# Odd pairs of a state-space scan: drives and half weighings on GpSimd, all sums on TensorE

## Chip, cores and metric

One Trainium2 chip, 8 cores. Each batch of four is computed by two cores; each core returns 256 of the 512 tokens. The metric is device time in microseconds, that of the slowest core, as the median over runs. Engines: PE is TensorE, DVE is VectorE, ACT is ScalarE, POOL is GpSimd, SP issues the DMAs.

## The reference

A decoder block on x of shape (4, 512, 128): a Mamba layer, then causal self-attention and cross-attention, then eight experts of which each token takes one. Only the Mamba layer is touched:

```python
dt = softplus(dt @ W_dt + b_dt); A = -exp(A_log)
def step(h, inp):                       # 512 tokens in order
    dt_t, B_t, C_t, x_t = inp
    dA = exp(dt_t[..., None] * A)       # 256 channels x 16 states
    h = dA * h + dt_t[..., None] * B_t[:, None, :] * x_t[..., None]
    return h, sum(h * C_t[:, None, :], axis=-1)
y = (ys + xc * Dp) * silu(z);  x = x + y @ W_out
```

## The kernel before

The 512 tokens form two chunks of 256 (c = 0, 1); the 16 states form eight pairs (p). One step of the scan stage is one (c, p) of the list `order`: 128 partitions hold channels, and the free dimension is two channel tiles x two states x 256 tokens, 1024 elements.

For each step four things are made. **Decays** dA: ScalarE, `decays` (L626), four exponentials, ring of three. **Drive** dt*B*x: TensorE multiplies u = dt*x, transposed in `uT`, with diagonal matrices of B values into two PSUM banks (`drive`, L1176, matmuls on L1193); GpSimd makes two of a step's four diagonals (`diagonal`, L497, product on L502) and ScalarE two (L643). In chunk 1 a small matmul (L1198) adds what chunk 0 left (`carried`, made by GpSimd's `carry_state`, L522). **C rows**: TensorE spreads two rows of C over all partitions into a PSUM bank (`spread_c`, L1201). Then VectorE scans (`scan`, L863, instruction on L868, dA from SBUF and the drive from PSUM, result `hs`) and weighs (`weigh`, L873, L885: hs times the C rows into the ring `wy` of three).

**Sums.** The 16 weighed states of a chunk are added in PSUM bank 5 by TensorE with an identity (`sum_states`, L1213; 512 columns for each state) or on GpSimd into `ysum` (`add_states`, L506, L520), which TensorE adds last (`add_pool_sum`). `PE_SUMS` says which: of an even pair the first state, of pair 7 both.

Each engine runs its own written-out order and waits on semaphores. VectorE: `scan(next)`, then `weigh(s)`. TensorE at step s: `spread_c(next)`, which waits until VectorE has weighed s, then `drive` three steps ahead, then the sum of s; `add_dp`, `turn_u(1)`, `project_out(0)`, `turn_xn(0)` and `project_kv(0)` stand between. `keep_busy` puts filler matmuls in (L1103). GpSimd at step s: diagonals three ahead, a share of the constants (`late_constants`, L463: memsets and the two pick matrices for attention), the additions, the carries. VectorE makes dt and u of both chunks (`steps_dt`, L846 to L860) and splits B and C into bf16 parts (`bc_parts`, L833). Behind the sum of a chunk come `gate_y` (L889), `project_out` and `residual1` (L896), then the norm `attn_xn`. SP queues the load of the expert weights behind `pad_row`, the last of GpSimd's constants.

## Time and profile before

| | us |
|---|---|
| median of 3 runs (lowest, highest) | 214.38 (213.52, 215.12) |
| the profiled execution's own time | 213.58 |
| its span on the slowest core (core 1) | 211.5 |
| spans of all cores | 209.0 to 211.5 |
| busy in the span: PE, DVE, ACT, POOL | 189.7, 129.5, 113.2, 50.8 |

Granted TensorE clock: 0.982 to 0.992 of 2.4 GHz on all cores. In the rows, a line of a timeline is: start in us, length in us, engine, line of the program, operation, output<-input with shapes, count, and in brackets the idle time before it with what ended it. fp32 matmuls are recorded as two instructions each.

### The profile page before, as it was taken

What the parts mean: (1) busy time and instruction counts of PE and PEld (TensorE: products, weight loads), DVE (VectorE), ACT (ScalarE), POOL (GpSimd) and SP (SyncE); (2) the same over time, 40 slices, a digit from 0 to 9 for tenths busy, and PEclk for the clock granted to TensorE, in tenths of its full rate; (3) what the DMA queues carried; (4) which work ended last, traced back from release to release, by engine and by line L of the source; (5) the groups of instructions that cost most, each with busy time, mean ns of one, the idle gap of its engine ahead of it and who ended that gap; (6) DMA issues with size and microseconds to landing.
All of it is one profiled execution on the core that took longest, in us unless ns stands there. A gap on an engine that the chain in (4) does not pass through costs nothing.

```text
span 211.5 us, 3449 instructions; the slowest of 8 cores (209.0 to 211.5 us)
## 1 busy us (share of the span) xinstructions
PE 189.7 (90%) x1250; PEld 123.9 (59%) x1250; DVE 129.5 (61%) x240; ACT 113.2 (54%) x249; POOL 50.8 (24%) x93
## 2 busy tenths in 40 slices
PE   7899957997699997897998999988899889999994
PEld 2545745655576875445664555534344455799994
DVE  2786798999958999964678974111693235211112
ACT  3579996396636441005785757832435731635350
POOL 6002414999993662700400000000000000000000
PEclk9999996999979999999999999999999999999999
DMA  4730000000004990145200000000000000000000
GB/s 86 185 138 0 3 3 0 0 2 0 0 3 163 291 335 7 32 56 51 55 19 1 1 4 1 3 0 0 3 2 2 3 0 3 0 0 0 3 2 25
DMA packets 5561, 7.84 MB, mean 37 GB/s; under 512 B 2255, under 2 KB 5161, under 8 KB 5161
## 3 DMA queue, kind: packets, MB, share of 16 engines
q1 hardware_dynamic: 5545, 7.63, 14.3%
q8 instruction: 10, 0.16, 0.3%
q14 instruction: 6, 0.05, 0.1%
HBM read 6.36 MB, written 0.13 MB: 31 GB/s over the span
## 4 chain that ended last, share of the span: by engine, by line
PE 58%; DVE 22%; POOL 6%; ACT 6%; issue 5%; DMA 1%; DVEq 0%; POOLq 0%; ACTq 0%
PE ps L1193 7%; PE ps L1564 7%; PE ps L1557 7%; DVE hs L868 6%; PE ps L1103 5%; DVE wy L885 3%; DVE negm L996 3%; PE ps L1339 3%; PE ps L1408 3%; PE ps L1223 3%; POOL ysum L520 2%; PE ps L1394 2%; PE ps L1365 2%; PE ps L1416 2%; DMA x_tok<-in_x 1%
## 5 line engine op out<-in xcount | busy, mean ns | idle before, releaser
L1193 PE MATMUL ps<-diag,uT 128*128 128x256 f32 x128 | 37.6, 423 | 2.9 <-POOL diag L502 2.9
L868 DVE TENSOR_TENSOR_SCAN hs<-dA,ps 128x1024 f32<-128x1024 f32 x16 | 36.5, 2283 | 5.6 <-PE ps L1193 5.4
L633 ACT ACTIVATE dA<-dts,a_neg 128x255 f32<-128x255 f32 x64 | 27.1, 494 | 10.0 <-DVE hs L868 10.0
L1103 PE MATMUL ps<-busy 128*128 128x512 bf16 x97 | 27.2, 405 | 1.2 <-DVE dA L816 1.2
L1193 PEld LDWEIGHTS ps<-diag,uT 128*128 128x128 f32 x128 | 23.6, 204 | 7.3 <-POOL diag L502 3.8
L520 POOL TENSOR_TENSOR ysum<-ysum,wy 128x512 f32<-128x512 f32 x16 | 20.4, 1272 | 9.7 <-DVE wy L885 8.8
L996 DVE TENSOR_REDUCE negm<-ps 128x1 f32<-128x384 f32 (+1 forms) x32 | 18.6, 619 | 4.1 <-PE ps L1366 3.9
L798 ACT ACTIVATE wy<-ps,cols 128x256 f32<-128x256 f32 x32 | 13.1, 469 | 13.0 <-PE ps L1564 11.3
L885 DVE TENSOR_TENSOR wy<-hs,ps 128x1024 f32<-128x1024 f32 x16 | 19.1, 1197 | 0.0
L756 ACT ACTIVATE hs<-ps 128x896 f32<-128x896 f32 x16 | 14.6, 915 | 7.1 <-PE ps L1396 7.0
L1564 PEld LDWEIGHTS ps<-w,wy 128*128 128x128 f32 x128 | 16.3, 192 | 0.8 <-issue 0.2
L1089 DVE SCALAR_TENSOR_TENSOR late<-ps,wte,late 128x128 f32<-128x128 f32 x16 | 4.9, 347 | 19.2 <-PE ps L1564 19.2
L1564 PE MATMUL ps<-w,wy 128*128 128x128 f32 x128 | 16.5, 276 | 0.0
L1103 PEld LDWEIGHTS ps<-busy 128*128 128x128 bf16 x97 | 9.4, 102 | 11.6 <-issue 4.1
L1557 PE MATMUL ps<-late,w 128*128 128x256 f32 x64 | 16.1, 382 | 0.0
L502 POOL TENSOR_TENSOR diag<-ident,bt 128x256 f32<-128x256 f32 x16 | 10.2, 641 | 24.7 <-ACT bt L608 14.8
L1014 DVE COPY spa<-ps 128x256 f32<-128x256 f32 x8 | 3.4, 425 | 15.8 <-PE ps L1514 9.3
L649 ACT ACTIVATE diag<-ident,bt 128x128 f32<-128x128 f32 x32 | 10.9, 388 | 2.9 <-PE ps L1193 2.8
L1210 PE MATMUL ps<-bcs,select 96*128 96x256 bf16 x32 | 6.1, 272 | 6.6 <-DVE wy L885 6.6
L1223 PE MATMUL ps<-wy,ident 128*128 128x512 f32 x22 | 11.5, 610 | 0.4 <-DVE wy L885 0.4
L1557 PEld LDWEIGHTS ps<-late,w 128*128 128x128 f32 x64 | 11.2, 191 | 1.1
L1365 PE MATMUL ps<-k_stack,q_stack 89*128 89x384 bf16 (+1 forms) x32 | 10.3, 356 | 0.4 <-DVE negm L996 0.2
(231 smaller groups left out, 299.3 us busy)
## 6 DMA issues: line engine op xcount, KB each, us to landing
w<-in_w SPq DMA_DIRECT2D x2, 2048.0 KB
mats<-in_mats SPq DMA_DIRECT2D x1, 1028.0 KB, 8.0
k_stack<-parts_k SPq DMA_DIRECT2D x11, 64.0 KB
k_stack<-parts_k SPq DMA_DIRECT2D x9, 38.5 KB
x_tok<-in_x SPq DMA_DIRECT2D x2, 128.0 KB, 2.9
w_in<-in_w_in SPq DMA_DIRECT2D x2, 128.0 KB, 3.2
rows<-in_rows SPq DMA_DIRECT2D x1, 196.0 KB, 7.9
out_x<-late SPq DMA_DIRECT2D x2, 64.0 KB, 1.6
```

The source lines that it names most:

```text
L520: pool_summed.by(pool.tensor_tensor(ysum[:, :, :], so_far, new, ALU.add), (c, p, n))
L633: last = nc.scalar.activation(dA[:, order.index((c, p)) % DA_RING, d, n, 1:CH], dts[:, c, d, 1:CH], ACT.Exp, scale=a_neg[:, d, 2 * p + n:2 ...
L756: probs.by(nc.scalar.activation(pth[:, h % PT_RING, :], psf[:, at:at + CAUSAL], ACT.Exp, scale=SCALE), h)
L868: last = nc.vector.tensor_tensor_scan(hs[:, p, :, :, :].rearrange("p d n t -> p (d n t)"), dA[:, k % DA_RING, :, :, :].rearrange("p d n t ...
L885: weighed.by(nc.vector.tensor_tensor(wy[:, k % W_RING, :, :, :].rearrange("p d n t -> p d (n t)"), hs[:, p, :, :, :].rearrange("p d n t -> ...
L996: s_max.by(nc.vector.tensor_reduce(negm[:, h // GH, i, h % GH:h % GH + 1], ps[:, n % MAX_RING, 0:CH + P * (i + 1)].unsqueeze(1), AX.X, ALU ...
L1103: mm(ps[:, bank, :], busy[:, 0:P], busy[:, :], start=True, stop=True)
L1193: last = mm(bank[:, :, tile(t)], uT[:, c, t, tile(d)], diag[:, k % DIAG_RING, 2 * t:2 * t + 2, :].rearrange("p n t -> p (n t)"), start=Tru ...
L1223: last = mm(two(ps[:, 5, :]), ident[:, :], wy[:, order.index((c, p)) % W_RING, :, n, :], start=(p == 0 and n == 0), stop=(p == PAIRS - 1 a ...
L1365: mm(ps[:, n % MAX_RING, 0:w], q_stack[0:KMAX, h, tile(i)], k_stack[0:KMAX, h, 0:w], start=True, stop=False)
L1557: up_ps.by(mm(ps[:, n // 2 % 4, chunk(n % 2)], w1[:, e, tile(f)], fxnT[:, :], start=True, stop=True), (e, f))
L1564: last = mm(ps[:, 4 + e % 2, tile(t)], h1[:, (e * FC + f) % H1_RING, tile(t)], w2[:, e, f, :], start=(f == 0), stop=(f == FC - 1))
```

## The change

Steps 1, 3, 5, ... of `order` (odd pairs, eight in all) no longer get their drive from TensorE. TensorE spreads the two B rows over all partitions (`spread_b`, five steps ahead), ScalarE copies them into the place of the states (`b_rows_copy`), and GpSimd multiplies them by u, once for each channel tile (`drive`), in chunk 1 also adding the carried value to the first token. The scan then reads dA and the drive from SBUF, in place. Of seven odd pairs VectorE weighs only the first state, and GpSimd the second (`weigh_second`), with the C row that ScalarE has copied into SBUF (`c_row_copy`). TensorE adds all 32 states (`sum_states`, `sum_second`); GpSimd's additions and VectorE's last one are gone, and the last pair is weighed in two halves. Chunk 1's dt and u are made by ScalarE (relu) and GpSimd (`second_steps`), chunk 0's `attn_xn` by GpSimd. GpSimd's memsets all run once the first norm is done (`wide_constants`), so the expert weights load earlier. On TensorE `turn_u(1)`, `project_out(0)`, `turn_xn(0)` and `project_kv(0)` each come a step later, and five fillers stand before the sums of steps 13 and 14; `gate_y(0)` on VectorE comes a step earlier, `values(0)` later. Diagonals are made for even pairs alone.

```diff
+B_AHEAD = 5
...
+        c_bank = lambda c, p: 0 if (c, p) == order[-1] else 4
+        by_pool = lambda c, p: order.index((c, p)) % 2 == 1
+        drive_bank = lambda c, p: DT * (order.index((c, p)) // 2 % DRIVE_RING)
+        b_bank = lambda c, p: 4 if (c, p) == order[1] else DT * ((order.index((c, p)) - B_AHEAD) // 2 % DRIVE_RING)
+        diag_at = lambda c, p: order.index((c, p)) // 2 % DIAG_RING
...
+            def wide_constants():
+                pool.wait_ge(m_xn.sem, m_xn.at((1, CT - 1)))
+                one(pool.memset(words(k2_stack[:, :, :]), 0.0), "k2")
...
+            def drive(c, p):
+                pool.wait_ge(b_sb.sem, b_sb.at((c, p)))
+                if c == 0:
+                    pool.wait_ge(dt_sb.sem, dt_sb.at((0, "u")))
+                else:
+                    pool.wait_ge(dt1_sb.sem, dt1_sb.at("u"))
+                b_rows = hs[:, p, 1, :, :]
+                times = lambda d: u[:, c, d, :].unsqueeze(1).to_broadcast([P, 2, CH])
+                pool_drive.by(pool.tensor_tensor(hs[:, p, 0, :, :], b_rows, times(0), ALU.mult), ((c, p), 1))
+                pool.wait_ge(pool_drive.sem, pool_drive.at(((c, p), 1)))
+                pool_drive.by(pool.tensor_tensor(b_rows, b_rows, times(1), ALU.mult), ((c, p), 2))
+                if c:
+                    pool.wait_ge(pool_drive.sem, pool_drive.at(((c, p), 2)))
+                    pool.wait_ge(carry.sem, carry.at(p))
+                    pool_drive.by(pool.tensor_tensor(hs[:, p, :, :, 0], hs[:, p, :, :, 0], carried[:, p, :, :], ALU.add), ((c, p), "carried"))
+
+            def weigh_second(c, p):
+                k = order.index((c, p))
+                pool.wait_ge(c_row_sb.sem, c_row_sb.at((c, p)))
+                pool.wait_ge(scanned.sem, scanned.at((c, p)))
+                if back(c, p, W_RING):
+                    pool.wait_ge(pe_summed.sem, pe_summed.at(back(c, p, W_RING)))
+                pool_weighed.by(pool.tensor_tensor(wy[:, k % W_RING, :, 1, :], hs[:, p, :, 1, :],
+                                                   c_row[:, c_row_at(c, p), :].unsqueeze(1).to_broadcast([P, DT, CH]), ALU.mult), (c, p))
+
+            def second_steps():
+                pool.wait_ge(relu1.sem, relu1.at(DT - 1))
+                pool.wait_ge(soft.sem, soft.at((1, "ln")))
+                dt1_sb.by(pool.tensor_tensor(dts[:, 1, :, :], dts[:, 1, :, :], spa[:, :, :], ALU.add), "dt")
+                pool.wait_ge(dt1_sb.sem, dt1_sb.at("dt"))
+                pool.wait_ge(silu.sem, silu.at(("x", 1, 1)))
+                dt1_sb.by(pool.tensor_tensor(u[:, 1, :, :], dts[:, 1, :, :], xc[:, 1, :, :], ALU.mult), "u")
...
-            for s in order[0:DIAG_RING]:
-                diagonal(*s)
+            wide_constants()
+            diagonal(*order[0])
+            diagonal(*order[2])
+            drive(*order[1])
+            CARRY_AT = {(0, 3): (0, 1), (0, 4): (2, 3), (0, 5): (4, 5), (0, 6): (6,), (0, 7): (7,)}
             for s in order:
-                if nxt(*s, DIAG_RING):
-                    diagonal(*nxt(*s, DIAG_RING))
-                late_constants(order.index(s))
-                add_states(*s)
-                if 4 <= order.index(s) < 4 + PAIRS // 2:
-                    carry_state(2 * (order.index(s) - 4))
-                    carry_state(2 * (order.index(s) - 4) + 1)
+                for p in CARRY_AT.get(s, ()):
+                    carry_state(p)
+                if nxt(*s, 3):
+                    if by_pool(*nxt(*s, 3)):
+                        drive(*nxt(*s, 3))
+                    else:
+                        diagonal(*nxt(*s, 3))
+                if s == (0, 0):
+                    second_steps()
+                if s in shared:
+                    weigh_second(*s)
+                if s == (0, 1):
+                    picks_q()
+                if s == (0, 3):
+                    picks_k()
+                if s == (1, 4):
+                    attn_xn0()
...
+            def b_rows_copy(c, p):
+                act.wait_ge(b_ps.sem, b_ps.at((c, p)))
+                if c:
+                    act.wait_ge(weighed.sem, weighed.at((0, p)))
+                    act.wait_ge(carry.sem, carry.at(p))
+                b_sb.by(nc.scalar.copy(hs[:, p, 1, :, :].rearrange("p n t -> p (n t)"), ps[:, b_bank(c, p), :]), (c, p))
+
+            def c_row_copy(c, p):
+                act.wait_ge(c_ps.sem, c_ps.at((c, p)))
+                if back(c, p, 4) in shared:
+                    act.wait_ge(pool_weighed.sem, pool_weighed.at(back(c, p, 4)))
+                c_row_sb.by(nc.scalar.copy(c_row[:, c_row_at(c, p), :], ps[:, c_bank(c, p), chunk(1)]), (c, p))
+
...
-                dve.wait_ge(drive_ps.sem, drive_ps.at((c, p)))
-                bank = DT * (k % DRIVE_RING)
-                last = nc.vector.tensor_tensor_scan(hs[:, p, :, :, :].rearrange("p d n t -> p (d n t)"),
-                                                    dA[:, k % DA_RING, :, :, :].rearrange("p d n t -> p (d n t)"),
-                                                    psf[:, bank * BANK:(bank + DT) * BANK], 0.0, ALU.mult, ALU.add)
-                scanned.by(last, (c, p))
+                states = hs[:, p, :, :, :].rearrange("p d n t -> p (d n t)")
+                if by_pool(c, p):
+                    dve.wait_ge(pool_drive.sem, pool_drive.at(((c, p), "carried" if c else 2)))
+                    driven = states
+                else:
+                    dve.wait_ge(drive_ps.sem, drive_ps.at((c, p)))
+                    driven = psf[:, drive_bank(c, p) * BANK:(drive_bank(c, p) + DT) * BANK]
+                scanned.by(nc.vector.tensor_tensor_scan(states, dA[:, k % DA_RING, :, :, :].rearrange("p d n t -> p (d n t)"),
+                                                        driven, 0.0, ALU.mult, ALU.add), (c, p))
...
+                if (c, p) in shared:
+                    weighed.by(nc.vector.tensor_tensor(wy[:, k % W_RING, :, 0, :], hs[:, p, :, 0, :],
+                                                       ps[:, c_bank(c, p), chunk(0)].unsqueeze(1).to_broadcast([P, DT, CH]), ALU.mult), (c, p))
+                    return
...
-                if s == (0, 0):
-                    steps_dt(1)
                 weigh(*s)
-                if s == (1, 1):
+                if s == (1, 0):
                     gate_y(0)
                 if s == (1, 3):
                     residual1(0)
-                if s == (1, 4):
-                    attn_xn(0)
-            last_w = wy[:, (len(order) - 1) % W_RING, :, :, :]
-            dve.wait_ge(weighed.sem, weighed.at(order[-1]))
-            weighed.by(nc.vector.tensor_tensor(last_w[:, :, 0, :], last_w[:, :, 0, :], last_w[:, :, 1, :], ALU.add), "added")
             split_rest("k0", ps[:, 7, 256:512], "bk1")
-            values(0)
...
+            def sum_second(c, p):
+                pe.wait_ge(pool_weighed.sem, pool_weighed.at((c, p)))
+                pe_summed.by(mm(two(ps[:, 5, :]), ident[:, :], wy[:, order.index((c, p)) % W_RING, :, 1, :], start=False, stop=(p == PAIRS - 1)), (c, p))
...
-                for n in PE_SUMS[c, p]:
+                for n in range(2):
+                    if (c, p) == order[-1] and n == 0:
+                        pe.wait_ge(weighed.sem, weighed.at("half"))
+                    else:
+                        pe.wait_ge(weighed.sem, weighed.at((c, p)))
                     last = mm(two(ps[:, 5, :]), ident[:, :], wy[:, order.index((c, p)) % W_RING, :, n, :], start=(p == 0 and n == 0),
-                              stop=(p == PAIRS - 1 and n == PE_SUMS[c, p][-1]))
+                              stop=(p == PAIRS - 1 and n == 1))
+                    if (c, p) in shared:
+                        return
                 pe_summed.by(last, (c, p))
-
...
+                if nxt(*s, B_AHEAD) and by_pool(*nxt(*s, B_AHEAD)):
+                    spread_b(*nxt(*s, B_AHEAD))
+                if nxt(*s, 3) and not by_pool(*nxt(*s, 3)):
+                    drive(*nxt(*s, 3))
+                if back(*s) in shared:
+                    sum_second(*back(*s))
                 if s == (1, 0):
-                    sum_states(0, PAIRS - 1)
-                if nxt(*s, 3):
-                    drive(*nxt(*s, 3))
-
-
+                    continue
                 if s == (1, 1):
                     sum_states(1, 0)
-                if s[1] == PAIRS - 1:
-                    if s == order[-1]:
-                        keep_busy(2, 1)
-                    add_pool_sum(s[0])
-                if s not in ((0, PAIRS - 1), (1, 0)):
-                    sum_states(*s)
+                if s == order[-3] or s == order[-2]:
+                    keep_busy(5, 1)
+                sum_states(*s)
                 if s[1] == 3:
                     add_dp(s[0])
-                if s == (0, 1):
+                if s == (0, 2):
                     turn_u(1)
-                if s == (1, 1):
+                if s == (1, 2):
                     project_out(0)
-                if s == (1, 4):
+                if s == (1, 5):
                     turn_xn(0)
-                if s == (1, 5):
+                if s == (1, 6):
                     project_kv(0)
```

## Rows read from the trace of the kernel before

**Rows 1.** VectorE's timeline from scan 0 to the gate of chunk 1

```profile
25.05 4.65 DVE L868 TENSOR_TENSOR_SCAN hs<-dA,ps 128x1024 f32<-128x1024 f32 x2 [0.49 <-PE ps L1193]
...
43.87 2.28 DVE L868 TENSOR_TENSOR_SCAN hs<-dA,ps 128x1024 f32<-128x1024 f32 x1
46.06 1.20 DVE L885 TENSOR_TENSOR wy<-hs,ps 128x1024 f32<-128x1024 f32 x1
47.17 2.28 DVE L868 TENSOR_TENSOR_SCAN hs<-dA,ps 128x1024 f32<-128x1024 f32 x1
...
54.71 2.29 DVE L868 TENSOR_TENSOR_SCAN hs<-dA,ps 128x1024 f32<-128x1024 f32 x1 [0.32 <-PE ps L1193]
...
75.62 0.41 DVE L899 TENSOR_TENSOR x<-x_tok,ps 128x256 f32<-128x256 f32 x1
...
76.88 2.29 DVE L868 TENSOR_TENSOR_SCAN hs<-dA,ps 128x1024 f32<-128x1024 f32 x1
79.08 1.20 DVE L885 TENSOR_TENSOR wy<-hs,ps 128x1024 f32<-128x1024 f32 x1
...
91.78 0.69 DVE L894 TENSOR_TENSOR yz<-ps,sz 128x512 f32<-128x512 f32 x1 [0.74 <-PE ps L1223]
```

**Rows 2.** TensorE's timeline in the scan stage

```profile
33.27 0.42 PE L1210 MATMUL ps<-bcs,select 96*128 96x256 bf16 x2 [3.76 <-DVE wy L885]
33.50 3.63 PE L1193 MATMUL ps<-diag,uT 128*128 128x256 f32 x8
...
38.05 1.89 PE L1193 MATMUL ps<-diag,uT 128*128 128x256 f32 x8
...
56.55 0.70 PE L1193 MATMUL ps<-diag,uT 128*128 128x256 f32 x2 [1.64 <-POOL diag L502]
...
66.56 0.59 PE L1193 MATMUL ps<-diag,uT 128*128 128x256 f32 x2
...
68.73 0.38 PE L1210 MATMUL ps<-bcs,select 96*128 96x256 bf16 x2
...
85.41 0.60 PE L1268 MATMUL ps<-axnT,mats 128*128 128x256 f32 x2
...
86.28 0.38 PE L1210 MATMUL ps<-bcs,select 96*128 96x256 bf16 x2
86.50 1.46 PE L1103 MATMUL ps<-busy 128*128 128x512 bf16 x6
```

**Rows 3.** The chain that ended last (start, length, what): one 512-column sum

```profile
71.29 0.87 PE ps L1223 x2
```

**Rows 4.** ScalarE's timeline: decays of step 0, a copy of 512 columns

```profile
20.60 1.69 ACT L633 ACTIVATE dA<-dts,a_neg 128x255 f32<-128x255 f32 x4
...
40.42 0.59 ACT L624 COPY uT<-ps 128x512 f32<-128x512 f32 x1 [3.36 <-PE ps L1098]
```

**Rows 5.** GpSimd's timeline: additions, carries, constants

```profile
37.93 1.27 POOL L520 TENSOR_TENSOR ysum<-ysum,wy 128x512 f32<-128x512 f32 x1
39.15 0.61 POOL L502 TENSOR_TENSOR diag<-ident,bt 128x256 f32<-128x256 f32 x1
...
51.19 0.36 POOL L525 TENSOR_TENSOR carried<-first_decay,hs 128x4 f32<-128x4 f32 x2
...
59.71 0.85 POOL L489 MEMSET late<- 128x896 f32 x1
60.62 0.83 POOL L491 CAST late<-ident 128x384 bf16<-128x384 f32 x1
```

**Rows 6.** L502 and L856 between 20 and 22 us, and L852 (timelines, line views)

```profile
20.06 0.65 POOL L502 TENSOR_TENSOR diag<-ident,bt 128x256 f32<-128x256 f32 x1 [14.84 <-ACT bt L608]
...
20.27 0.98 DVE L856 SCALAR_TENSOR_TENSOR u<-dts,cols,xc 128x512 f32<-128x512 f32 x1
...
L502 POOL TENSOR_TENSOR diag<-ident,bt x3: 607/648/1056, 20.1 to 21.7; 128x256 f32<-128x256 f32 x3
...
L852 DVE TENSOR_TENSOR dts<-dts,spa 128x512 f32<-128x512 f32 x2 | 1.4, 692 | 0.6 <-ACT spa L620 0.4
```

More of the change, by code:

```diff
@@ L251, in decoder_kernel @@
         back = lambda c, p, k=1: order[order.index((c, p)) - k] if order.index((c, p)) >= k else None
-        PE_SUMS = {(c, p): (0,) if (c, p) == order[-1] else (0, 1) if p == PAIRS - 1 else (0,) if p % 2 == 0 else () for c, p in order}
-        POOL_SUMS = {s: tuple(n for n in (1, 0) if n not in PE_SUMS[s] and s != order[-1]) for s in order}
         BY_DVE = {("k1", 0), ("q2", 1)}
@@ new lines, in wide_constants @@
+            def wide_constants():
+                pool.wait_ge(m_xn.sem, m_xn.at((1, CT - 1)))
+                one(pool.memset(words(k2_stack[:, :, :]), 0.0), "k2")
+                one(pool.memset(k2_stack[64:96, :, :].bitcast(FP32)[:, :, 0:SK // 2], ONES), "k2_ones")
+                one(pool.memset(ctx4[:, :, :], 0.0), "ctx4")
+                one(pool.memset(k_stack[64:96, :, :].bitcast(FP32)[:, :, 0:CH // 2], ONES), "k")
+                one(pool.memset(v1a[:, :, :, :], 0.0), "v1")
+                one(pool.memset(v1a[:, :, :, HD:HD + 1], 1.0), "v1_one")
+                one(pool.memset(v2a[:, :, :], 0.0), "v2a")
+                one(pool.memset(v2b[:, :, :], 0.0), "v2b")
+                one(pool.memset(v2a[:, :, HD:HD + 1], 1.0), "v2a_one")
+                for c in range(GH):
+                    rows_c = slice(32 * c, 32 * c + SK - P)
+                    one(pool.memset(v2b[rows_c, :, :].rearrange("p (g c) x -> p g c x", c=GH)[:, :, c, HD:HD + 1], 1.0), f"v2b_one{c}")
+                pool.wait_ge(cols_in, 16)
+                one(pool.tensor_scalar(pad_col[:, :], col("valid"), -1.0, -NEG, ALU.add, ALU.mult), "pad_col")
+                one(pool.tensor_scalar(pad_row[:, :], ident[0:H, 0:1].to_broadcast([H, CH]), 0.0, pad_col[0:H, 0:1], ALU.mult, ALU.add), "pad_row")
@@ new lines, in picks_q, with picks_k @@
+            def picks_q():
+                settle()
+                one(pool.memset(pick_q[:, :, PARTS * HD:32], 0.0), "pick0")
+                one(pool.tensor_copy(pick_q[:, :, 0:PARTS * HD].rearrange("p h (r e) -> p h r e", e=HD),
+                                     by_head.unsqueeze(2).to_broadcast([P, H, PARTS, HD])), "pick_q")
+            def picks_k():
+                settle()
+                pick_k_sb.by(pool.memset(pick_k.rearrange("p h m -> p (h m)").bitcast(FP32), 0.0), "zero")
+                pool.wait_ge(pick_k_sb.sem, pick_k_sb.at("zero"))
+                pick_k_sb.by(pool.tensor_copy(pick_k[:, :, (PARTS - 1) * HD:PICK_W].rearrange("p h (j m) -> p h j m", m=32)[:, :, :, 0:HD],
+                                              by_head.unsqueeze(2).to_broadcast([P, H, PARTS, HD])), "ones")
@@ L978, in _ @@
             residual1(1)
-            attn_xn(1)
+            values(0)
+            attn_xn1()
             split_rest("q", ps[:, 0, 0:NQ], "bq1")
@@ L1172, in turn_u @@
                     for d in range(DT):
-                        last = tr(ps[:, 7, t * DI + d * P:t * DI + (d + 1) * P], u[:, d, tile(t)])
+                        last = tr(ps[:, 7, t * DI + d * P:t * DI + (d + 1) * P], u[:, c, d, tile(t)])
                 ut_ps.by(last, c)
@@ L1211, in spread_c, with spread_b @@
                 c_ps.by(last, (c, p))
+            def spread_b(c, p):
+                pe.wait_ge(bc_split.sem, bc_split.at((c, "p2")))
+                if (c, p) == order[1]:
+                    pe.wait_ge(consts.sem, consts.at(f"select{PARTS}"))
+                    pe.wait_ge(silu.sem, silu.at("z"))
+                elif (c, p) == order[3]:
+                    pe.wait_ge(xp_sb.sem, xp_sb.at((1, "dt")))
+                else:
+                    pe.wait_ge(scanned.sem, scanned.at(back(c, p, B_AHEAD)))
+                for n in range(2):
+                    at = 2 * p + n
+                    last = mm(ps[:, b_bank(c, p), chunk(n)], select[:, at:at + 1].to_broadcast([PARTS * 2 * N, P]), bcs[:, c, :], start=True, stop=True)
+                b_ps.by(last, (c, p))
@@ L1281, in _ @@
             spread_c(*order[0])
-            drive(*order[1])
             project_b(1)
```

217 lines of the change are left out of this document (98 added, 119 removed).

## Prediction

> **What bounds the kernel now.** I first read the spans and granted clocks of all cores: the two dies agree, so core 1 can be read as it stands. Then the page's busy shares by slice: PE is busy everywhere, VectorE is above nine tenths only in the scan stage, GpSimd is busy in its first part. Then VectorE's timeline. Sixteen steps, one for each (chunk, pair), run back to back from 25.05 to the gate of chunk 1 at 91.78; I number them 0 to 15 and the pair of step k "pair k". Start to start a scan takes 2.19 (43.87 to 46.06) and a weighing 1.11 (46.06 to 47.17), so a step is 3.30 us when nothing is late [rows 1]. Scan 8 (first of chunk 1) starts at 54.71 and the weighing of pair 12 at 79.08, so it ends near 80.2 [rows 1]. Read the stage as three pieces: 25.05 to 54.71 (29.7 us), 54.71 to 80.2 (25.5), 80.2 to 91.78 (11.6). What stands behind the gate is hardly touched by the change, so the whole effect is how much the gate of chunk 1 moves.
>
> TensorE's timeline shows what the other side costs: one 512-column sum 0.87 [rows 3]; a drive of chunk 1 with its carries 2.17 (66.56 to 68.73), of chunk 0 1.7 to 1.9; a spread of C rows 0.22 (86.28 to 86.50); K and V of chunk 0 0.87 (85.41 to 86.28); a filler 0.21 [rows 2]. Twice PE stood idle, 3.76 and 1.64 us, and behind the first wait eight drive matmuls took 3.63 instead of 1.89 us at a granted clock that had fallen toward the lower level, 1.2 GHz: 1.74 us lost for one such fall [rows 2].
>
> **The change, part by part.**
>
> VectorE loses work. Seven of eight odd weighings become half as wide (1.11 to about 0.6, saves 0.5 each, 3.6); the four operations of chunk 1's dt and u go to ScalarE and GpSimd (2.3); attn_xn(0) goes to GpSimd (1.5) and the last add becomes a split weighing (0.7). In all 8 us, if scans start on time. Scans stay 16 of 2.19; the odd ones now read both inputs from SBUF. The trace has no such scan; below and above I take the same 2.19, since the rate is one recurrence per element in both.
>
> TensorE about breaks even. It drops 8 drives (4 x 1.8 and 4 x 2.17, 16 us) and gains 32 sums where there were 13 (19 x 0.87, 16.5) and 8 spreads of B (1.8).
>
> ScalarE gets 8 copies of 512 columns at 0.59 [rows 4], 7 short ones and 2 relus, and loses 16 diagonal products. It idles between steps before; hidden.
>
> GpSimd gets most. An operation of 512 columns takes 1.27, 1.22 start to start (37.93 to 39.15); a diagonal is 0.61 [rows 6], two carries 0.36, the two pick casts 0.83 each, pick_k's memset 0.85 [rows 5]. A drive is two 512-column products, 2.6 us, and 2.9 with the carried add; a half weighing 1.2. The memsets move to 8 to 18 us, in a hole that GpSimd sits in until 20.06; they touch no tile in use then, so I take 0 (above: half a us if VectorE's casts wait for them, absorbed by waits there). The expert weights load earlier, too: no one waits for them in either place.
>
> **The term that decides: one SBUF interface for two engines.** The trace shows it directly. VectorE's L856 has two SBUF tensor inputs and took 0.98 us, where L852, also two inputs of 512 columns, takes 0.69. It began at 20.27 while GpSimd's first diagonal ran (20.06 to 20.71) and ended 0.54 behind that diagonal's end, about what 512 elements take. GpSimd's second diagonal, right behind the first, took 1056 ns instead of 607 to 648 and so ended near 21.73, 0.48 behind L856's end [rows 6]. So each held the other off for its whole instruction, and the one that asked first went first. All scans before read one input from PSUM and are free of this. After, the eight odd scans read dA and hs, both in SBUF, against a GpSimd that is full.
>
> The Trainium skill says the same in "SBUF — State Buffer", section "Who interferes with whom": a VectorE instruction with two SBUF inputs contends with a GpSimd instruction that reads SBUF, and the second to issue blocks fully. By that rule the trace agrees (0.98 against 0.69 us); the rule gives the forecast below, and its absence the rival without contention. The half of the change that looks free on the share of busy time is not.
>
> The chain with this lock, chunk 0. In the head GpSimd's drive of pair 1 (from about 22.9: decays of pair 0 to 22.3, a copy of 0.59 [rows 4]) collides with VectorE's casts of chunk 1's B and C parts, which stand in front of scan 0: three short operations each wait for a product of 1.2. Scan 0 then moves from 25.05 to 27.0 (bound: 25.2, if VectorE is served first each time). Scans 0 and 1 end at 31.4; GpSimd has been waiting since about 30 for relus and the scan. From there it and the odd scans follow each other on the interface with no gap:
> second_steps 2.5; diagonal 4 0.6; weigh_second 1 1.2; scan 3 2.15; pick_q cast 0.8; drive 5 2.6; carries 0.4; diagonal 6 0.55; scan 5 2.15; weigh_second 3 1.15; pick_k 1.75; carries 0.4; drive 7 2.6; carries and scan 7 2.6; diagonal 8 0.6.
> Sum 22.0, so diagonal 8 is ready at 53.4, drive 8 at 55.6, and scan 8 starts at 55.7: 1.0 later than now. VectorE's saving in chunk 0 is gone in waits.
>
> Chunk 1, counted from the start of scan 8. VectorE: scans 8 and 9, weighings 7 and 8: 6.1. PE has by then 0.87 (rest of step 5), 3.05 (step 6: two spreads, three sums), 3.26 (step 7: spread, drive, sum) and 1.31 (spreads, second sum of pair 7): 8.5. The gate of chunk 0 stands before scan 10 now and waits for it: 8.7, a stall of 2.6. Gate 0.65, scan 10, weighing 9: 12.1; PE was idle for 3.6. Step 9 on PE: spread, drive 12, three sums, 5.0: 17.1; weighing 11 ends at 18.4 (spread, ScalarE's copy). Step 10: two spreads, three sums, project_out(0): 21.0; residual1(0) waits for it, then takes 1.26 (75.62 to 76.88) [rows 1]: 22.4. Scan 13 and weighing 12: 25.7. Now it is 25.5: no gain. From there PE is the bound: 9 sums 7.8, 10 fillers 2.1, 3 spreads 0.66, transposes 0.3, K and V 0.87, in all 11.7, gate 0.2 later: 11.9, now 11.6. Sum 37.6 from scan 8, so the gate comes at 93.3, 1.5 later than 91.78.
>
> Two PE idles of my chain, 3.8 us before drive 8 and 3.6 us behind the gate of chunk 0, are as long as the one that the lower clock followed; each would cost 1.74 [rows 2]. Both lengths are differences of larger sums, so I charge one: gate at 95.0, 3.3 later (0 falls 1.5, two 5.0). Against the profiled execution's own time of 213.58 that is 216.9; the median of the runs is 0.8 above it, so 214.38 + 3.3 = 217.7.
>
> **Rivals.**
> - *Arbitration favours VectorE* (or the idles are short). Scan 0 keeps 25.2 and the chain behind it moves 1.8 earlier; with one fall the gate comes at 93.2: +1.5, 215.9, between 214.3 and 217.6. For it: no row shows who wins when both ask behind each other. Against: where the trace shows two in a row the first to ask won.
> - *No contention for scans* (the other side). A scan uses half of VectorE's reading rate and may leave the interface open. Then chunk 0 is VectorE's: 8 scans 17.5 and the weighings 6.3 put scan 8 at 48.9, drive 8 a little behind, 49.4. With 37.6 the gate comes at 87.0: 4.8 earlier, 3.1 with one fall: 211.3 (209.6 to 213). It decides from the point where odd scans run beside GpSimd's products at 2.28 us each and GpSimd's stay at 1.27. Against it: L856 [rows 6].
> - *Worse*: both clock falls and a queue of two GpSimd products ahead of each odd scan of chunk 1, 1.3 more for three of them: +9 at most, near 221.
> - *The work does not move*: the memsets cannot fill the hole before 20.06 and push diagonal 0. By my sum of their rows they need 9.8 us with gaps (the 0.85 of pick_k's is one such [rows 5]) from about 8.1 and end near 17.9; GpSimd idled 14.84 us up to 20.06 [rows 6], so 2 us are left. Small.
>
> **How the numbers follow.** Forecast (lock, one or two falls) 0.40; VectorE favoured 0.34, half of it within 1%; no contention 0.18, most of it over 1% faster; worse 0.08. One per cent is 2.1 us, about what a measurement of this kernel tells from no change. Faster 0.14, same 0.21, slower 0.65. The range takes in the no-contention case with one fall at its low end and both falls at its high end: 211.3 to 220.8. The likeliest one's own range is 215.9 to 219.4.
>
> **What would show it.** Step 1: scans of odd pairs with a mean clearly over 2.28 us or started while a GpSimd operation ends, and GpSimd products over 1.27 beside them; if both stay, the lock was wrong. Step 2: scan 0 near 27; scan 8 near 55.7 to 57.5, released by PE, that in turn waited for diagonal 8. Step 3: VectorE idle near 2.6 before the gate of chunk 0 and before residual1(0). Step 4: 11.9 from the end of weighing 12 to the gate, with PE without a gap. Step 5: a granted clock under 1 in the slices behind PE's long waits. Steps 3 and 4 do not hang on the lock. Scan 8 before 51 would sink the forecast.

## The result

| | before | after |
|---|---|---|
| median, us (lowest, highest), same chip | 214.55 (213.52, 215.12) | 227.02 (226.04, 227.95) |
| span of core 1, us | 211.5 | 223.8 |
| spans of all cores, us | 209.0 to 211.5 | 221.4 to 223.8 |
| granted TensorE clock of the cores | 0.982 to 0.992 | 0.953 to 0.962 |
| gate of chunk 1 on core 1, us | 91.78 | 98.72 |
| first self-attention maximum on TensorE, core 1, us | 102.41 | 113.25 |

The ratio is 1.059 (95% interval 1.052 to 1.066): slower by 12.5 us. Forecast were 217.7 and 220.8 as the upper end. The direction is right, the size falls out of the range. On core 1 the gate of chunk 1 moves by 6.9 us, and the span by 12.3: another 5.4 us come behind the gate, where I had forecast none.

The views below are read in the order of the forecast steps, all on core 1, whose rows the prediction used as well. First **the interface**: VectorE's and GpSimd's groups by line, of after (busy us, mean ns).

```profile
L942 DVE TENSOR_TENSOR_SCAN hs<-dA,hs 128x1024 f32<-128x1024 f32 x8 | 20.4, 2555 | 1.5 <-POOL hs L526 1.5
L942 DVE TENSOR_TENSOR_SCAN hs<-dA,ps 128x1024 f32<-128x1024 f32 x8 | 18.2, 2281 | 4.6 <-PE ps L1267 4.6
...
L524 POOL TENSOR_TENSOR hs<-hs,u 128x512 f32<-128x512 f32 x8 | 12.2, 1526 | 1.2 <-ACT hs L678 1.1
L538 POOL TENSOR_TENSOR wy<-hs,xnT 128x512 f32<-128x512 f32 x7 | 10.9, 1557 | 8.3 <-ACT xnT L684 8.3
L526 POOL TENSOR_TENSOR hs<-hs,u 128x512 f32<-128x512 f32 x8 | 10.2, 1275 | 0.6
```

The two forms of scan differ only in where the drive lies. From PSUM all eight take 2.28; from SBUF the mean is 2.56. Single instructions show what the mean hides. VectorE's timeline of after:

```profile
26.48 2.29 DVE L942 TENSOR_TENSOR_SCAN hs<-dA,ps 128x1024 f32<-128x1024 f32 x1
28.68 2.27 DVE L942 TENSOR_TENSOR_SCAN hs<-dA,hs 128x1024 f32<-128x1024 f32 x1
...
57.39 2.29 DVE L942 TENSOR_TENSOR_SCAN hs<-dA,ps 128x1024 f32<-128x1024 f32 x1 [2.72 <-PE ps L1267]
...
61.14 2.70 DVE L942 TENSOR_TENSOR_SCAN hs<-dA,hs 128x1024 f32<-128x1024 f32 x1
...
66.61 0.69 DVE L971 TENSOR_TENSOR yz<-ps,sz 128x512 f32<-128x512 f32 x1 [1.65 <-PE ps L1307]
...
69.99 3.05 DVE L942 TENSOR_TENSOR_SCAN hs<-dA,hs 128x1024 f32<-128x1024 f32 x1
...
82.07 0.42 DVE L976 TENSOR_TENSOR x<-x_tok,ps 128x256 f32<-128x256 f32 x1 [1.72 <-PE ps L1335]
...
86.65 2.28 DVE L942 TENSOR_TENSOR_SCAN hs<-dA,ps 128x1024 f32<-128x1024 f32 x1
...
98.72 0.69 DVE L971 TENSOR_TENSOR yz<-ps,sz 128x512 f32<-128x512 f32 x1 [1.17 <-PE ps L1319]
```

And GpSimd's timeline of after at two of those places:

```profile
60.41 1.28 POOL L538 TENSOR_TENSOR wy<-hs,xnT 128x512 f32<-128x512 f32 x1 [1.50 <-ACT xnT L684]
61.64 3.27 POOL L524 TENSOR_TENSOR hs<-hs,u 128x512 f32<-128x512 f32 x1
...
69.62 1.27 POOL L526 TENSOR_TENSOR hs<-hs,u 128x512 f32<-128x512 f32 x1
70.97 2.06 POOL L530 TENSOR_TENSOR hs<-hs,carried 128x4 f32<-128x4 f32 x1
```

Read them across. GpSimd's half weighing of 60.41 ends at 61.69. The scan asked for the interface at 61.14, got it when that weighing ended, and ended at 63.84: 0.42 late. The product that GpSimd started at 61.64 had to wait for that scan and took 3.27 instead of 1.27, to 64.91. At 69.99 a scan waits for the product of 69.62 (3.05 instead of 2.28), and an addition of four elements in each partition behind it, 0.20 elsewhere, takes 2.06 because it asked after the scan and ends with it, at 73.03. A scan from SBUF that meets no GpSimd work (28.68) takes 2.27, so the operand's place alone costs nothing.

Next **TensorE**, its timeline of after: the three long waits, and what runs behind them.

```profile
32.20 0.58 PE L1288 MATMUL ps<-bcs,select 96*128 96x256 bf16 x2 [4.97 <-DVE wy L962]
...
33.01 3.62 PE L1319 MATMUL ps<-wy,ident 128*128 128x512 f32 x4
...
54.02 0.70 PE L1267 MATMUL ps<-diag,uT 128*128 128x256 f32 x2 [3.28 <-POOL diag L512]
...
70.17 0.58 PE L1288 MATMUL ps<-bcs,select 96*128 96x256 bf16 x2 [3.60 <-DVE wy L959]
...
77.96 0.38 PE L1288 MATMUL ps<-bcs,select 96*128 96x256 bf16 x2
```

The busy time by stretch of after (PEclk is the granted clock; the last two stretches are read further down):

```profile
33.00:50.00 17.00, 17.00 (x58) 10.01 (x57) 15.34 (x10) 12.29 (x35) 14.82 (x17) 0.84 0.03 12
50.00:62.00 12.00, 8.72 (x30) 4.91 (x29) 7.21 (x5) 5.12 (x14) 10.34 (x13) 0.86 0.00 0
62.00:76.00 14.00, 10.40 (x39) 7.38 (x37) 11.37 (x8) 6.84 (x18) 11.28 (x9) 0.76 0.00 1
...
110.00:113.00 3.00, 0.00 (x0) 0.00 (x0) 0.00 (x0) 0.10 (x1) 0.25 (x1) 1.00 0.66 55
113.00:117.00 4.00, 3.75 (x20) 2.04 (x20) 1.61 (x3) 1.37 (x2) 0.00 (x0) 0.57 0.64 62
```

The columns are the stretch and its length, the busy time of PE, PEld, DVE, ACT and POOL with their instructions, the clock, the DMA share and GB/s. Each wait is followed by a fallen clock. Behind the first, four sum instructions (two sums, 0.87 each in before [rows 3]) take 3.62 us instead of 1.74; behind the third, step 9 lasts from 70.17 to 77.96, 7.8 us instead of the 5.0 of my sum.

Last, **what stands behind the gate**. TensorE's timeline of after, the projection of K of chunk 0 and the first maximum (L1455):

```profile
95.92 0.59 PE L1361 MATMUL ps<-axnT,mats 128*128 128x256 f32 x2
...
108.53 0.86 PE L1429 MATMUL ps<-parts_k,late 128*96 128x256 bf16 x6
113.25 0.32 PE L1455 MATMUL ps<-k_stack,q_stack 89*128 89x384 bf16 x1 [3.86 <-issue]
```

The DMA issues of SyncE, of after:

```profile
97.06 2.11 SPq L384 DMA_DIRECT2D k_stack<-parts_k  x3
99.21 1.27 SPq L423 DMA_DIRECT2D k_stack<-parts_k  x2
100.52 11.47 SPq L384 DMA_DIRECT2D k_stack<-parts_k  x14
```

The same of before, and then its first maximum in TensorE's timeline:

```profile
86.54 2.11 SPq L371 DMA_DIRECT2D k_stack<-parts_k  x3
88.69 1.27 SPq L410 DMA_DIRECT2D k_stack<-parts_k  x2
92.70 3.90 SPq L371 DMA_DIRECT2D k_stack<-parts_k  x6
```

```profile
102.41 0.33 PE L1365 MATMUL ps<-k_stack,q_stack 89*128 89x384 bf16 x1
```

K of chunk 0 is projected at 95.92 instead of 85.41 [rows 2], 10.5 later. From it ScalarE and VectorE make three bf16 parts, and eleven transfers stack them in `k_stack`, the operand of all maxima (of the last fourteen issues of after six are theirs; the others belong to the cross-attention's K). VectorE makes parts 1 and 2 behind the gate, so the last six of before go out at 92.70, behind its gate at 91.78. From the first issue to the first maximum it is about 16 us in both kernels: 86.54 to 102.41 before, 97.06 to 113.25 after. In before the maximum came without an idle row; after, TensorE has run out of other work and stands idle for 3.86 us while the DMA share is 0.66. The first maxima then run at a clock of 0.57. So the span: 10.5 (K later) + 0.3 (16.2 instead of 15.9) + 1.5 left behind the first maximum, where the clock has fallen, makes 12.3. Without the wait for the transfers the maximum could have come 3.86 us sooner: the gate of chunk 1 is no longer what sets the end. It is so on all eight cores of after: each waits 2.5 to 3.9 us before its first maximum, and behind it each takes 110.5 to 111.3 us to the end of its span, where every core of before takes 109.0 or 109.1.

### The profile page after: what moved, and what is told of

It reads as the page before. It is cut to its first block, busy times and chain, and to the rows that moved or that the text cites. A ratio compares the mean times of both kernels' runs of the same rounds, so it can differ in the third digit from the quotient of the medians.

```text
span 223.6 us, 3380 instructions; the slowest of 8 cores (221.4 to 223.8 us)
## 1 busy us (share of the span) xinstructions
PE 194.9 (87%) x1214; PEld 121.5 (54%) x1222; DVE 126.9 (57%) x234; ACT 114.8 (51%) x250; POOL 70.7 (32%) x98
## 4 chain that ended last, share of the span: by engine, by line
PE 52%; DVE 10%; issue 3%; ACT 3%; DVEq 0%; ACTq 0%
PE ps L1655 6%; PE ps L1648 6%; PE ps L1319 5%; PE ps L1173 5%; PE ps L1429 3%; DVE negm L1066 3%; PE ps L1267 3%; PE ps L1498 3%; PE ps L1455 2%; PE ps L1506 2%; PE ps L1484 2%; PE ps L1442 1%; DVE negm L1111 1%; PE ps L1512 1%; PE ps L1307 1%
## 5 line engine op out<-in xcount | busy, mean ns | idle before, releaser
L1319 PE MATMUL ps<-wy,ident 128*128 128x512 f32 x50 | 26.6, 650 | 0.0
L1173 PE MATMUL ps<-busy 128*128 128x512 bf16 x87 | 24.4, 403 | 1.7 <-DVE dA L890 1.2
L1267 PE MATMUL ps<-diag,uT 128*128 128x256 f32 x64 | 21.2, 462 | 3.5 <-POOL diag L512 3.5
L942 DVE TENSOR_TENSOR_SCAN hs<-dA,ps 128x1024 f32<-128x1024 f32 x8 | 18.2, 2280 | 5.2 <-PE ps L1267 5.2
L942 DVE TENSOR_TENSOR_SCAN hs<-dA,hs 128x1024 f32<-128x1024 f32 x8 | 20.2, 2524 | 1.6 <-POOL hs L526 1.6
L678 ACT COPY hs<-ps 128x512 f32<-128x512 f32 x8 | 4.6, 580 | 23.1 <-PE ps L1302 23.1
L1267 PEld LDWEIGHTS ps<-diag,uT 128*128 128x128 f32 x64 | 12.9, 225 | 5.3 <-POOL diag L512 3.7
L1319 PEld LDWEIGHTS ps<-wy,ident 128*128 128x128 f32 x50 | 10.6, 216 | 9.0 <-issue 8.1
L1455 PE MATMUL ps<-k_stack,q_stack 89*128 89x384 bf16 (+1 forms) x32 | 10.7, 371 | 3.8 <-issue 3.3
L538 POOL TENSOR_TENSOR wy<-hs,xnT 128x512 f32<-128x512 f32 x7 | 10.9, 1558 | 9.8 <-ACT xnT L684 9.8
L524 POOL TENSOR_TENSOR hs<-hs,u 128x512 f32<-128x512 f32 x8 | 12.2, 1529 | 1.2 <-ACT hs L678 1.1
```

What stands on the lines that cost most here:

```text
L524: pool_drive.by(pool.tensor_tensor(hs[:, p, 0, :, :], b_rows, times(0), ALU.mult), ((c, p), 1))
L942: scanned.by(nc.vector.tensor_tensor_scan(states, dA[:, k % DA_RING, :, :, :].rearrange("p d n t -> p (d n t)"), driven, 0.0, ALU.mult, AL ...
L1173: mm(ps[:, bank, :], busy[:, 0:P], busy[:, :], start=True, stop=True)
L1267: last = mm(bank[:, :, tile(t)], uT[:, c, t, tile(d)], diag[:, diag_at(c, p), 2 * t:2 * t + 2, :].rearrange("p n t -> p (n t)"), start=Tru ...
L1319: last = mm(two(ps[:, 5, :]), ident[:, :], wy[:, order.index((c, p)) % W_RING, :, n, :], start=(p == 0 and n == 0), stop=(p == PAIRS - 1 a ...
L1455: mm(ps[:, n % MAX_RING, 0:w], q_stack[0:KMAX, h, tile(i)], k_stack[0:KMAX, h, 0:w], start=True, stop=False)
```

## The experiments

Ratios are to the kernel before on the same chip; its medians beside them were 214.49, 214.63 and 214.64. "Less" and "more" are against after's 227.02.

**One part each: K earlier, K later, no shared interface, no split weighings.** The first takes back only the place of the K chain:

```diff
-                if s == (1, 5):
+                if s == (1, 4):
                     turn_xn(0)
-                if s == (1, 6):
+                if s == (1, 5):
                     project_kv(0)
```

> The changed kernel with turn_xn(0) and project_kv(0) one step earlier on TensorE (behind steps 12 and 13), all else as it is. Theory A (the end hangs on the first K part: eleven transfers behind it keep the queue busy for about 16 us and PE waits 3.9 us for them): the first part of K comes 2 to 3.5 us earlier and the whole kernel is 2 to 5 us faster than the changed one, about 223. Theory B (only the gate of chunk 1 counts, as predicted): K and V's 0.87 us only change places in PE's queue, and the time stays within 0.7 us of 227.

Measured: 220.79, 1.028 (1.024 to 1.032), so 6.2 less, more than the 2 to 5 I had expected. The slowest core of this execution is core 0. Its gate of chunk 1 stands at 98.38, where core 0 of after has 97.15: later by 1.2. Yet its first transfer goes at 92.84 instead of 95.49, its first maximum comes at 109.79 instead of 110.91, behind a wait of 0.74 instead of 3.10, and its span is 218.8 instead of 221.5:

```profile
109.79 0.32 PE L1455 MATMUL ps<-k_stack,q_stack 89*128 89x384 bf16 x1 [0.74 <-issue]
```

Over the eight cores the median of the first maximum is 108.9 instead of 111.7. The seven other cores have no wait there at all; their first maximum comes 10.5 us behind their gate, so with K early the gate sets the end again. And no core's clock falls: 109.0 or 109.1 us follow the first maximum, instead of 110.5 or more.

The mirror image puts the K chain one step later in the kernel before:

```diff
-                if s == (1, 5):
+                if s == (1, 6):
                     project_kv(0)
```

> The kernel before with project_kv(0) one step later (behind step 14 instead of 13), nothing of the change in it. Theory A: the first part of K comes about 2.5 to 3.3 us later, of which some 2 us were slack (DMA share falls to a tenth at 100 us, the wait is at 102.4), so about 0.5 to 1.5 us slower, with the start of a new wait of PE before its first maximum matmul. Theory B: 0.0 to 0.9 us slower, from K and V standing in front of the last sums, and no wait for the transfers.

Measured: 220.93, 1.026 (1.020 to 1.033), 6.4 us more than before, where I had expected 0.5 to 1.5. The profiled execution is the fastest of the four (218.46; the others 220.75 to 221.15), and its slowest core is core 5. Against core 5 of before its first transfer goes at 88.34 instead of 84.89, its gate stands at 90.44 instead of 90.14, its first maximum comes at 104.79 instead of 102.02, and its span is 216.3 instead of 211.0. Over the eight cores the first transfer is 3.3 to 5.7 us later, the gate only 0.2 to 2.5, the first maximum 2.4 to 5.4. TensorE's timeline and three stretches of this kernel on core 5:

```profile
104.79 0.48 PE L1365 MATMUL ps<-k_stack,q_stack 89*128 89x384 bf16 x1 [3.56 <-issue]
```

```profile
98.00:104.00 6.00, 3.05 (x26) 1.65 (x24) 2.29 (x8) 2.98 (x6) 2.63 (x8) 0.96 0.65 56
104.00:106.00 2.00, 1.21 (x7) 0.53 (x10) 0.59 (x2) 0.00 (x0) 0.00 (x0) 0.50 0.64 59
106.00:110.00 4.00, 4.00 (x25) 2.40 (x20) 1.86 (x3) 1.92 (x3) 0.00 (x0) 0.50 0.42 39
```

I had expected far less, because I thought that the chain had 2 us of room in before. It had less. On seven cores of before the first maximum comes 10.6 us behind the gate, without an idle row, and on core 5 it already waits for 1.08 us. A stretch of core 1 of before, whose maximum comes at 102.41:

```profile
100.00:101.00 1.00, 0.82 (x7) 0.51 (x7) 0.49 (x2) 0.79 (x3) 0.57 (x2) 1.00 0.01 1
```

The transfers' bytes are through by about 100. In the eighth run below, SyncE waits for these transfers before it goes on. The same stretch of its core 3, and the issue with which SyncE goes on there:

```profile
100.00:101.00 1.00, 0.00 (x0) 0.00 (x0) 0.01 (x1) 0.66 (x1) 0.65 (x3) 1.00 0.03 8
```

```profile
101.35 0.61 SPq L384 DMA_DIRECT2D k_stack<-parts_k  x1
```

By that, the room on core 1 was about 1 us or less (an estimate from these two rows).

The cores of this one execution also show what the lower clock behind the wait costs. Three of them (0, 5, 6) have it, as above, and take 111.5 or 111.6 us from the first maximum to the end of the span. The other five wait for 1.4 to 3.0 us as well, keep a clock of 1.00, and take 109.0 or 109.1, as in before. Core 1 is one of these:

```profile
105.80 0.32 PE L1365 MATMUL ps<-k_stack,q_stack 89*128 89x384 bf16 x1 [3.02 <-issue]
```

```profile
106.00:110.00 4.00, 4.00 (x43) 2.41 (x42) 2.87 (x6) 2.74 (x4) 0.00 (x0) 1.00 0.56 62
```

So here the clock costs 2.5 us on the cores that have it, beside the delay. On core 5 the two are the whole 5.3 us of longer span: 2.8 and 2.5.

The third lets the odd scans read the PSUM drive of the pair before them in place of the SBUF drive, which GpSimd still makes. The odd pairs so get the wrong drive: this kernel only prices the interface. Three waits go with the operand, as a PSUM bank comes free one scan later:

```diff
-                    driven = states
+                    b = drive_bank(*back(c, p))
+                    driven = psf[:, b * BANK:(b + DT) * BANK]
```

> The changed kernel whose odd scans read their drive from the PSUM banks of the pair before instead of SBUF: GpSimd, ScalarE and TensorE do all their work with all waits, but no scan has two SBUF inputs any more (the output is not the reference's: odd pairs use the wrong drive). Theory A (one SBUF read interface for the whole instruction): all scans 2.28 us, GpSimd's products all 1.27, scan 8 starts near 50 to 52 instead of 57.4, and the time falls by 4 to 8 us. Theory C (GpSimd is too full by itself, the interface costs little): scan 8 starts no earlier than 56 and the time falls by less than 1.5 us.

Measured: 221.31, 1.031 (1.027 to 1.034), 5.7 less. Its groups on VectorE and GpSimd:

```profile
L943 DVE TENSOR_TENSOR_SCAN hs<-dA,ps 128x1024 f32<-128x1024 f32 x16 | 36.4, 2281 | 1.9 <-PE ps L1268 1.9
```

```profile
L524 POOL TENSOR_TENSOR hs<-hs,u 128x512 f32<-128x512 f32 x8 | 10.2, 1278 | 1.2 <-ACT hs L678 1.1
...
L538 POOL TENSOR_TENSOR wy<-hs,xnT 128x512 f32<-128x512 f32 x7 | 8.9, 1272 | 12.8 <-ACT xnT L684 12.8
...
L544 POOL TENSOR_TENSOR dts<-dts,spa 128x512 f32<-128x512 f32 x1 | 1.3, 1267 | 1.7 <-ACT dts L671 1.7
```

GpSimd does the same work, and every stretched instruction is back at its own length (1526, 1557 and 2707 ns in after). So it was the shared interface that stretched them: here both engines are as full, and with one operand in PSUM neither holds the other off. On core 4 scan 8 starts at 52.83 instead of after's 57.55, and the gate comes at 92.19 instead of 96.96. The late K chain is still there, with a wait of 4.64 us before the first maximum.

The fourth gives VectorE all weighings again:

```diff
-        shared = [s for s in pool_pairs if s != order[-1]]
+        shared = []
```

> The changed kernel without its part in which GpSimd weighs the second state of seven odd pairs: VectorE weighs whole pairs again, ScalarE copies no C rows. GpSimd loses 7 x 1.2 us of reading work, VectorE gains 7 x 0.5 us. Theory A (interface and a full GpSimd set chunk 0): scan 8 starts 1 to 3 us earlier than at 57.4, the waits of weighings 5, 7 and 11 for the copied row vanish, and the whole is 1 to 5 us faster. Theory D (the sharing does what it is for, VectorE is the bound): 1 to 3.5 us slower.

Measured: 224.67, 1.047 (1.043 to 1.051), 2.35 less. On core 1 scan 0 to scan 8 takes 28.8 us (28.11 to 56.88) where after takes 30.9 (26.48 to 57.39); on the seven others it is 26.2 to 26.5 where after takes 30.9 to 31.1. Part of that is lost again in chunk 1: over the cores the median gate comes only 2.7 us earlier. The 0.5 us that VectorE saves on each weighing is worth less than the 1.27 that GpSimd, then the bound of chunk 0, has to put in.

**The clock.** Fillers in the three long waits of after, each placed where TensorE would stand idle:

```diff
+                if s == order[0]:
+                    keep_busy(18, 7)
...
+                if s == (0, 5):
+                    pe.wait_ge(ut_sb[1].sem, 1)
+                    keep_busy(12, 7)
...
                 if s == (1, 0):
+                    keep_busy(14, 7)
                     continue
```

> The changed kernel with filler matmuls in TensorE's three long waits of the scan stage: 18 before the C row of step 1, 12 before drive 8, 14 behind the second sum of pair 7 (each filler 0.21 us, all shorter than the waits of 5.0, 3.3 and 3.6 us). Theory F (the lower granted clock behind those waits costs what the rows say): no stretch of the scan stage under 0.95, the step behind the gate of chunk 0 takes 5 instead of 8 us, and the time falls by 3 to 6 us. Theory G (the engines wait for each other anyway): less than 1.5 us.

Measured: 222.26, 1.036 (1.030 to 1.042), 4.8 less. The cores' mean clocks rise to between 0.975 and 1.000. Its stretches (core 3), to be laid beside the 0.86 and 0.76 of after:

```profile
50.00:62.00 12.00, 11.20 (x49) 6.42 (x48) 8.46 (x6) 6.70 (x19) 11.76 (x14) 1.00 0.00 1
62.00:76.00 14.00, 13.42 (x57) 7.53 (x56) 11.85 (x8) 6.86 (x18) 10.51 (x10) 1.00 0.00 0
```

The wait before the first maximum stays, 4.28 us there, 3.1 to 4.3 over the cores. Behind it the clock falls on seven cores and not on core 4, which waits for 3.23 us and then takes 109.0 us to the end; its span is 216.2, the shortest. The same means in the kernel before, 14 and 6 fillers in its two waits:

> The kernel before with fillers in its two waits ahead of a fallen clock: 14 before the C row of step 1, 6 before drive 8. If the combined version's 0.8% over the kernel before is only the clock held up, this gains as much or more: the two slow stretches are worth 1.7 and about 1.4 us, so 1.5 to 3 us faster, 211.5 to 213. If TensorE was not on the path there (VectorE has the drives of steps 3 and 8 to wait for, so it should be): under 0.7.

Measured: 215.23, 1.000 (0.997 to 1.003), where I had expected a gain of 1.5 to 3. But the edit did more than I meant. In before, six fillers stand ahead of the C row of the last pair; here their two lines came to stand inside the new `if s == (0, 5)`, where they are never reached. On every core TensorE now waits for 1.74 us before the sum that follows, instead of 0.44. On cores 2 and 4 the clock falls behind that wait. TensorE's timeline and a stretch of core 2:

```profile
87.08 2.08 PE L1223 MATMUL ps<-wy,ident 128*128 128x512 f32 x2 [1.74 <-DVE wy L885]
```

```profile
86.00:90.00 4.00, 2.70 (x4) 1.34 (x6) 3.68 (x6) 0.00 (x0) 1.68 (x2) 0.50 0.45 63
```

Those two cores have spans of 212.9 and 212.4, and the slowest core is the metric. The six others keep 1.000 from end to end and have 209.6 to 210.3. So the median says nothing on what the 20 fillers are worth; whether they win anything once the six are back is open. The six undisturbed cores still say something. Their gate of chunk 1 comes at 89.7 to 90.1. In before it comes at 89.3 to 90.1 on the six cores whose clock fell once, in the stretch from 33 to 38 us: no gain shows from keeping it (or the fillers cost what it won). It comes at 91.2 and 91.8 on cores 7 and 1, whose clock fell a second time (0.72 from 56 to 62): that one, by the comparison with the six, cost about 1.5 to 2. So a fallen clock has no fixed price: 4.8 us for those of after, little for the first of before. That it hangs on whether the others wait for TensorE in that stretch is argued, not shown.

**Is the K chain slowed by other transfers?** The DMAs of the cross-attention's K go out behind those of chunk 0 on the same queue. A wait of SyncE keeps them back until chunk 0 is in, first with K late in before, then with K early in after:

```diff
+            sp.wait_ge(stack_in["k0"], STACKED["k0"])
             for j in range(PARTS):
                 stack(sp, "k2", j, k2_stack[:, :, 0:SK])
```

> The kernel before with K of chunk 0 projected one step later, as in the earlier run that was 6.4 us slower, and with the nine transfers of the context's K stack held back until the eleven of chunk 0's have landed. Theory H (the two groups share the queue's bandwidth once the second starts near 100 us, which turns 2 us of lateness into 4.6): PE's wait of 3.56 us shrinks to under 1.5, its clock does not fall, and the time is within 2 us of the kernel before. Theory I (eleven transfers simply take 16 us from the first issue on): the wait stays above 2.5 us and the time at 219 to 221.

> The changed kernel with K of chunk 0 projected a step earlier and the context's transfers held back behind chunk 0's. Theory H: the remaining wait of 0.74 us goes too, 0.5 to 1.5 us faster than the 220.8 of the earlier-K run. Theory I: no difference to it, within 0.4 us.

Measured for the first: 219.78, 220.48 and 221.86 in three executions, and 356.29 us in the fourth, the profiled one, for a reason that is not known; there is no ratio and no profile to use, only that the three lie about where the run without the wait lies (218.46 to 221.15). For the second: 221.09, 1.030 (1.026 to 1.033), against 220.79. That pair can show little, since only one core of the run without the wait stood idle for the transfers. Better evidence lies in the profiles of all runs. Where TensorE waited for its first maximum, the maximum came 14.3 to 17.1 us after the first transfer's issue with nothing held back (before, after, runs one to five), and 15.1 to 16.8 in the eighth and twelfth run below, which hold the others back. So the other transfers don't slow these enough to be seen.

**All of it together.** K early, the SyncE wait, fillers of 18, 6 and 12, no fillers before the last sums, and split weighings only for the three odd pairs of chunk 1, where VectorE and not GpSimd is the bound:

```diff
-        shared = [s for s in pool_pairs if s != order[-1]]
+        shared = [s for s in pool_pairs if s != order[-1] and s[0]]
```

> All that helped together: earlier K, held-back context transfers, fillers (18, 6, 12) in the long waits, none before the sums of steps 13 and 14, and GpSimd weighs second states only in chunk 1 (three pairs), where it has room. If the causes add, 227.0 falls by 6.2 (K), 0.5 to 1 (transfers), 3 to 5 (clock), 1 to 3 (interface in chunk 0) and 1 to 2 (fillers at the end): 211 to 215, about the kernel before. If they hide behind each other: 216 to 219.

Measured: 213.29, 0.992 (0.989 to 0.995). It is faster than both kernels, by 1.3 and 13.7 us; against before that is not the split work alone, since before's clocks are 0.982 to 0.992. Scan 8 starts at 54.00, the gate comes at 89.28 and the first maximum at 101.53 (core 3); all clocks are 0.999 or 1.000. Three variants of it:

> The combined version with odd scans that read the drive of the pair before from PSUM (output not the reference's; every wait and all of GpSimd's work stays). It prices the shared read interface where nothing else is late: theory A says odd scans of 2.86, 3.31 and 2.64 us all fall to 2.28, scan 8 comes 1 to 3 us earlier and the time is 1.5 to 4 us under 213.3. If GpSimd's own length is the limit there: under 0.7.

Measured with the odd scans on PSUM, as in the third run: 211.10, 0.984 (0.981 to 0.986), 2.2 less. Again the odd pairs get the wrong drive. That is what the interface still costs in the best version.

> The combined version with the second state of all seven odd pairs on GpSimd, as in the change, instead of three. Theory A: the four more half weighings of chunk 0 (1.2 us each on the interface) push diagonal 8, scan 8 comes 1.5 to 3 us later, 1 to 3 us slower than 213.3. Theory D (VectorE is the bound, 4 x 0.5 us saved): up to 2 us faster.

> The combined version with every pair weighed whole by VectorE. Against the three of the combined version VectorE has 1.5 us more in chunk 1 and GpSimd 3.6 less; weighings no longer wait for a C row copied by ScalarE (1.05 us at step 11). I expect -0.5 to +1.5 us against 213.3; theory D says +1.5.

Measured with all seven split weighings: 216.02, 1.007 (1.004 to 1.011). With none: 215.33, 1.002 (1.000 to 1.005). Three is best, by 2.7 and 2.0 us. With seven, scan 8 is late again: at 55.6 to 58.98, where with three it starts at 53.9 to 54.5. VectorE's timeline of the slowest core of that kernel (core 2):

```profile
58.98 2.29 DVE L943 TENSOR_TENSOR_SCAN hs<-dA,ps 128x1024 f32<-128x1024 f32 x1 [3.72 <-PE ps L1268]
```

## Why the prediction was right and wrong

**Step 1, the lock: right.** Odd scans average 2.56 us, GpSimd's products up to 3.27, and both go back to 2.28 and 1.27 when the scan's operand moves (third run). My choice of 2.19 for a scan from SBUF was right where it meets nothing. The one that asks first goes first, as I had read it from two rows [rows 6]: the rows at 61.14 and 61.64 above show both sides of it. Scan 0 came at 26.48, nearer to the 27.0 of that reading than to the 25.2 of the rival in which VectorE is favoured. The rival without contention is out. The Trainium skill's "SBUF — State Buffer", section "Who interferes with whom", has it as an exclusive lock on a port pair that GpSimd shares with VectorE, and names a VectorE instruction with two SBUF inputs beside a GpSimd instruction that reads SBUF as such a case; 3.27 us for a 1.27 us product behind a scan agrees.

**Step 2, chunk 0: right.** Scan 0 came at 26.48 (forecast 27.0) and scan 8 at 57.39 (forecast 55.7 to 57.5), released by a drive that had waited for diagonal 8. The drive began at 54.02, where the sum of interface times has the diagonal ready at 53.4.

**Step 3, the stalls of chunk 1: there, but smaller.** 1.65 before the gate of chunk 0 and 1.72 before residual1(0), forecast 2.6 each. What I had not on the list is a wait of 2.25 us for ScalarE's C row before weighing 11, itself late through the slow step 9.

**Step 4: right.** From the end of weighing 12, where the next scan begins (86.65), to the gate at 98.72 it is 12.1, forecast 11.9.

**Step 5, the clock: mis-sized.** "I charge one", I wrote of two idles near the edge. Both were followed by a fall, and the second cost more than 1.74: step 9 took 2.8 us longer than my sum (with fillers in the waits, fifth run, it takes 5.1). The gate moved 6.9, where both falls should have given 5.0 and my one 3.3. Fillers (fifth run) show that the clock in these three waits was worth 4.8 us.

**The step that failed** is in the first paragraph: "What stands behind the gate is hardly touched by the change, so the whole effect is how much the gate of chunk 1 moves." The diff moves `project_kv(0)` from step (1, 5) to (1, 6), and I priced its matmuls (0.87) in TensorE's queue but not the eleven DMAs that hang on them. The rows of before could have told: K at 85.41 [rows 2], its first transfer at 86.54, and the maximum at 102.41. Moved with its step in a TensorE queue that is itself late, the chain came 10.5 us later, 3.6 more than the gate, and idled TensorE into the lower clock. The first two runs show it from both sides: one step earlier wins 6.2 us although the gate comes later, one step later in the kernel before loses 6.4, although the gate of its slowest core moves by 0.3. What comes on top behind the first maximum is the lower clock there: 1.5 us on core 1 of after. Cores that wait and keep their clock (five in the second run, one in the fifth) take the 109.0 us of before from there.

The step was not the only miss: the gate's 6.9 against my 3.3 is 3.6 more, by the rows from the falls and waits under steps 3 and 5.

The runs do not add up to after's 12.5 us one by one. K early gives back 6.2, no lock 5.7, the clock 4.8, in all 16.7: the parts overlap, presumably since each makes TensorE wait less somewhere; no run takes them away in pairs to show it.

## What to carry to other kernels

When an edit moves a step in an engine's order, follow the longest chain that hangs on it, transfers included, to the first instruction that needs the result, and ask how much idle time stands there in the trace of before; an absence of a wait row means either ample room or almost none, and only when the last transfer was through tells which. Compare a core with the same core: the slowest core of one profile can stand some 2 us off the slowest of another for its own reasons (before's eight span 209.0 to 211.5). And read a diff for what its indentation takes along: the six lost fillers of the ninth run hid the answer to its question. Before work goes to GpSimd, look where VectorE's operands lie: two SBUF inputs beside a full GpSimd cost 5.7 us here, one in PSUM nothing. Give GpSimd the split work only in the stages where it isn't the bound: three of seven pairs beat both all and none.
